# Second half's first normalisations on ScalarE, the opening steps in another order, seven more constant matrix products

**Profile.** One profiled execution on the slowest core, in us unless ns is written; L12 is line 12 of the kernel. 1 busy time (PEld: TensorE's weight loads), 2 busy tenths in 40 slices (PEclk: granted clock), 3 DMA queues, 4 the chain that ended last, 5 costly groups with the idle time before them and its releaser, 6 DMA issues.

```text
span 303.6 us, 4378 instructions
## 1 busy us (share of the span) xinstructions
PE 291.7 (96%) x1573; PEld 194.3 (64%) x1573; DVE 175.8 (58%) x270; ACT 118.4 (39%) x197; POOL 159.2 (52%) x184
## 2 busy tenths in 40 slices
PE   6888989999999999999999999989999999999995
PEld 4785547665565657556565655646577888788784
DVE  3784796565725784684545745678887622333303
ACT  1552345453634132444635535223045730146500
POOL 4878259995391311155474284630467585047650
PEclk9795899999999999999999999999999999999999
DMA  7999618108000212010110011210020000200003
GB/s 256 328 286 208 101 35 124 33 1 121 2 0 2 69 36 71 0 35 13 37 35 26 2 35 38 69 35 2 0 69 1 3 1 32 73 35 0 0 2 138
DMA packets 11749, 17.86 MB, mean 59 GB/s; under 512 B 848, under 2 KB 6224, under 8 KB 11728
## 3 DMA queue, kind: packets, MB, share of 16 engines
q1 hardware_dynamic: 6624, 12.49, 12.7%
q0 software_dynamic: 4960, 4.98, 10.1%
q10 hardware_dynamic: 144, 0.12, 0.1%
HBM read 20.46 MB, written 2.10 MB: 74 GB/s over the span
## 4 chain that ended last, share of the span: by engine, by line
PE 85%; POOL 6%; DVE 4%; issue 2%; DMA 1%; ACT 1%; DVEq 0%; POOLq 0%
PE bank L593 15%; PE bank L594 15%; PE bank L690 15%; PE bank L561 8%; PE bank L563 8%; PE bank L562 8%; PE bank L652 5%; PE bank L624 3%; PE bank L630 2%; PE bank L555 2%; DMA early<-in_params 1%; PE bank L643 1%; PE bank L642 1%; PE bank L615 1%; POOL root L1079 1%
## 5 line engine op out<-in xcount | busy, mean ns | idle before, releaser
L1162 POOL TENSOR_TENSOR hidl<-hid,hidh 128x512 f16<-128x512 f32 x28 | 33.3, 1189 | 47.8 <-ACT hidh L756 47.6
L593 PE MATMUL bank<-xh,gatew 128*128 128x512 f16 (+1 forms) x136 | 45.5, 353 | 2.6 <-ACT XT L785 1.4
L594 PE MATMUL bank<-xl,gatew 128*128 128x512 f16 (+1 forms) x136 | 45.4, 353 | 0.0
L593 PE MATMUL bank<-xh,upw 128*128 128x512 f16 (+1 forms) x136 | 44.8, 348 | 0.0
L594 PE MATMUL bank<-xl,upw 128*128 128x512 f16 (+1 forms) x136 | 44.8, 348 | 0.0
L690 PE MATMUL bank<-downw,hidh 128*128 128x512 f16 x112 | 42.5, 380 | 0.0
L690 PE MATMUL bank<-downw,hidl 128*128 128x512 f16 x112 | 42.4, 379 | 0.0
L1168 POOL TENSOR_TENSOR actl<-hid,acth 128x512 fp32r<-128x512 f32 (+1 forms) x22 | 28.7, 1307 | 25.9 <-ACT acth L763 25.7
L1079 POOL TENSOR_TENSOR root<-var,powers 128x4 f32<-128x4 f32 (+1 forms) x25 | 23.6, 949 | 23.5 <-DVE var L942 19.9
L830 ACT ACTIVATE silu<-bank,early 128x512 f32<-128x512 f32 x28 | 19.2, 687 | 41.1 <-PE bank L594 41.1
L1011 DVE SCALAR_TENSOR_TENSOR hid<-bank,early,silu 128x512 f32<-128x512 f32 x28 | 21.0, 751 | 19.8 <-PE bank L594 19.3
(11 more groups left out here) (158 smaller groups left out, 607.1 us busy)
## 6 DMA issues: line engine op xcount, KB each, us to landing
X<-in_x SPq DMA_DIRECT2D x8, 256.0 KB, 5.6
out_x<-X SPq DMA_DIRECT2D x8, 256.0 KB, 2.0
downw<-in_down POOLq DMA_DIRECT2D x2, 896.0 KB, 8.3
stage<-in_v SPq DMA_DIRECT2D x6, 256.0 KB, 2.6
stage<-in_mask SPq DMA_DIRECT2D x4, 256.0 KB, 7.0
upw<-in_up POOLq DMA_DIRECT2D x1, 1024.0 KB, 11.9
gatew<-in_gate POOLq DMA_DIRECT2D x1, 1024.0 KB, 12.5
stage<-in_weight SPq DMA_DIRECT2D x4, 256.0 KB, 2.6
```

The source lines that it names most:

```text
L593: pe.matmul(bank_of(key)[:, c], w, xh[b][:, k, c], start=(k == 0), stop=False)
L594: mm = pe.matmul(bank_of(key)[:, c], w, xl[b][:, k, c], start=False, stop=(k == KT - 1))
L1162: pool.tensor_tensor(hidl[:, n % FT, :], hid[:, n % UNITS, :], hidh[:, n % FT, :], ALU.subtract).then_inc(hid_lo, 1)
```

**Starting point.**

- time, median of 3 runs (lowest to highest): 305.38 us (305.12 to 306.18)
- the profiled execution's own time / its span: 305.49 us / 303.6 us
- TensorE matmul (PE) busy: 291.7 us, 96% of the span
- GpSimd (POOL) busy: 159.2 us, 52%
- VectorE (DVE) busy: 175.8 us, 58%
- ScalarE (ACT) busy: 118.4 us, 39%
- granted TensorE clock, mean: 0.977
- TensorE busy in 60 to 200 us: 140.0 of 140 us
- TensorE busy in 0 to 40 us: 32.4 of 40 us

**Reference program.**

```python
# layer 0
xn = layernorm(x)                      # over the 512 numbers of a token
h  = xn @ Win.T + bin                  # 64 numbers a token, then 4 small blocks of scan and MLP
a  = small_network(h) @ Wout.T + bout
hidden = silu(xn @ gate.T * gate_s) * (xn @ up.T * up_s)   # 1,792 wide, codes are -1, 0, 1
x  = x + a + hidden @ down.T * down_s
# layer 1: layernorm again, a block-masked product, a low-rank gated MLP, both added to x
```

**Change tried.** Layer 0's normalisations of the second half go from VectorE to ScalarE as `root * x + (-mean * root)`; the negated mean comes from VectorE and its product with the root from GpSimd. In the prologue the first two roots and the first load of codes come ahead of `seed 0`; the centring of the rows and of `win` moves into the prologue; the other loads move. SyncE waits for the first load of codes before it issues the remaining loads (W1, the broadcast rows, the masks). The constant products that TensorE runs at the start go from 11 to 15, and three more stand ahead of the first product of block 0. All places in the list are set anew.

```diff
-    place(W2_AT, [[("rows",), ("centre", "win")], [("centre", "w2")]])
+    place(W2_AT, [[("centre", "w2")]])
...
-PROLOGUE = ((("seed", 0), ("stats", 0), ("stats", 1), ("norm", 0), ("seed", 1), ("norm", 1), ("stats", 2)),
-            (("xt", 0), ("codes", 0), ("load", 0), ("norm", 2), ("seed", 2), ("stats", 3), ("grow", 0)),
+PROLOGUE = ((("stats", 0), ("stats", 1), ("load", 0), ("norm", 0), ("seed", 0), ("stats", 2), ("norm", 1), ("seed", 1)),
+            (("xt", 0), ("codes", 0), ("norm", 2), ("seed", 2), ("stats", 3), ("grow", 0)),
             (("xt", 1), ("codes", 1), ("first", 0, 0), ("norm", 3), ("load", 1), ("grow", 1)),
-            (("xt", 2), ("first", 0, 1), ("xcopy", 0), ("first", 1, 0), ("grow", 2), ("grow", 3)),
-            (("xt", 3), ("first", 1, 1), ("xcopy", 1), ("first", 2, 0), ("first", 2, 1), ("xcopy", 2),
+            (("xt", 2), ("rows", 0), ("first", 0, 1), ("xcopy", 0), ("first", 1, 0), ("grow", 2), ("grow", 3)),
+            (("xt", 3), ("centre", 0), ("first", 1, 1), ("xcopy", 1), ("first", 2, 0), ("first", 2, 1), ("xcopy", 2),
              ("first", 3, 0), ("first", 3, 1), ("xcopy", 3)))
...
-WARM = 11
+WARM = 15
+FILL = 3
...
-LOAD_AT = (0.2, 0, 7.1, 16.2)
-GROW_AT = (0, 0, 0.1, 0.5, 0.5, 0.5)
-LN_AT = (0.1, 1.1, 1.2, 1.4, 1.7, 4.1, 4.4, 5.0, 6.4)
+LOAD_AT = (1.8, 1.9, 15.7, 12.9)
+GROW_AT = (0, 0, 0, 0, 0.6, 0.8)
+LN_AT = (0, 0, 0, 0, 0.4, 2.2, 4.7, 6.7, 8.4)
...
-XT_AT = (4.5, 6.6, 8.9, 9.3)
-XCOPY_AT = (7.5, 8.0, 9.1, 9.9)
+XT_AT = (4.3, 5.8, 8.0, 9.5)
+XCOPY_AT = (5.3, 7.4, 8.7, 10.0)
...
+            sp.wait_ge(codes_in[0], 16)
             for n in range(FIRST_LOADS, NSTAGE):
                 load(n)
...
+            def constants():
+                pe.matmul(banks[0][:], onesr[:], onesr[:, 0:1].to_broadcast([P, D]), start=True, stop=True)
...
+                    if (t, f) == (0, 0):
+                        for _ in range(FILL):
+                            constants()
...
+                if kind == "norm" and step[1:3] == (0, 1):
+                    t = step[3]
+                    act.wait_ge(nmr_ready, 1)
+                    wait_full(act, ("xt", 0, t))
+                    act.activation(XN[:, t, :], X[:, TPB + t, :], ACT.Identity, bias=nmr[:, 1, t:t + 1],
+                                   scale=root[NBLK][:, t:t + 1]).then_inc(xn_act, 1)
...
+                    if step[1:3] == (0, 1):
+                        emit(dve.tensor_scalar(nmr[:, 0, :], mv[:, :, 0], -1.0, None, ALU.mult), neg_ready, hold=False)
...
+                    if step[1:3] == (0, 1):
+                        pool.wait_ge(neg_ready, 1)
+                        pool.wait_ge(root_ready[NBLK], rooted[NBLK])
+                        pool.tensor_tensor(nmr[:, 1, :], nmr[:, 0, :], root[NBLK][:], ALU.mult).then_inc(nmr_ready, 1)
```

More of the change, by code:

```diff
@@ L163, in build_order @@
                       "codes": [("cast", "gate", t), ("cast", "up", t)], "seed": [("seed", t)],
-                      "first": [("first", t, *f)], "load": [("load", t)], "grow": [("grow", t)]}.get(kind, [(kind, 0, t)])
+                      "first": [("first", t, *f)], "rows": [("rows",)], "centre": [("centre", "win")], "load": [("load", t)], "grow": [("grow", t)]}.get(kind, [(kind, 0, t)])
     order.append(("decay",))
@@ L186 @@
 U1_AT = 85
-LOAD_AT = (0.2, 0, 7.1, 16.2)
-GROW_AT = (0, 0, 0.1, 0.5, 0.5, 0.5)
-LN_AT = (0.1, 1.1, 1.2, 1.4, 1.7, 4.1, 4.4, 5.0, 6.4)
-TABLE_AT = (5.3, 7.8, 8.1, 13.3)
-XT_AT = (4.5, 6.6, 8.9, 9.3)
-XCOPY_AT = (7.5, 8.0, 9.1, 9.9)
[L193 to L206, removed]
+LOAD_AT = (1.8, 1.9, 15.7, 12.9)
+GROW_AT = (0, 0, 0, 0, 0.6, 0.8)
+LN_AT = (0, 0, 0, 0, 0.4, 2.2, 4.7, 6.7, 8.4)
+TABLE_AT = (5.1, 5.4, 6.1, 10.4)
+XT_AT = (4.3, 5.8, 8.0, 9.5)
@@ new lines @@
+XCOPY_AT = (5.3, 7.4, 8.7, 10.0)
+W1_AT = (5.8, 7.4)
+W2_AT = (8.6,)
+WOUT_AT = (32.2,)
+XBIAS_AT = (22.6, 29.3)
+MASK_AT = (33.1, 37.8, 39.5, 41.3, 42.4)
+U1_CAST_AT = (45.3,)
+V1_AT = (48.1, 52.0, 56.9, 60.1, 65.6, 68.0)
+U2_AT = (73.0, 73.8, 75.3)
+CHAIN_AT = ((1.6, 5.3, 7.5, 7.5, 10.1, 11.4, 13.4, 14.2, 15.2, 17.4, 19.2, 21.4, 21.5, 26.1, 27.3, 28.9, 30.2, 32.6, 34.6, 35.5, 37.2, 37.9, 41.6, 44.4, 45.5, 45.8, 47.7, 50.0, 51.2, 53.7, 55.4, 58.2, 59.1, 61.0, 62.4, 63.7, 66.1, 69.6, 72.0, 73.1, 74.6, 75.5), (12.3, 14.4, 15.7, 16.3, 18.1, 19.6, 23.3, 24.5, 26.1, 27.3, 29.3, 31.3, 32.4, 35.0, 37.3, 38.6, 38.7, 41.5, 42.0, 44.7, 46.0, 46.0, 50.3, 52.9, 53.6, 54.6, 55.1, 58.3, 60.2, 61.3, 64.2, 66.7, 68.6, 69.5, 72.8, 74.4, 75.3, 76.1, 78.2, 78.7, 82.0, 82.5))
@@ L209, in place_psum @@
+WMASK_AT = (67.6, 69.3, 75.7, 75.9)
+W_AT = (82.3, 83.1, 85.4, 87.1)
+LN1_AT = ((76.0, 76.1, 76.1, 76.9, 76.9, 78.0, 78.4, 78.4, 78.4, 80.2, 81.0, 81.3, 82.1), (82.0, 86.3, 87.4, 90.0, 90.1, 91.6, 92.9, 93.4, 94.6, 95.5, 96.4, 97.7, 98.8))
+YBIAS_AT = ((99.7, 103.0, 104.8, 108.7), (111.4, 116.1, 128.2, 128.7))
+V2_AT = (88.4,)
 def place_psum(order):
@@ L322, in two_layers @@
         st = sb("st", [P, TPB, 6])
+        nmr = sb("nmr", [P, 2, TPB])
         mv = sb("mv", [P, TPB, 2])
@@ L409, in two_layers @@
         low_ready = [sem(f"low_ready{b}") for b in range(NBLK)]
+        xn_act, nmr_ready, neg_ready = sem("xn_act"), sem("nmr_ready"), sem("neg_ready")
         row_ready, ones_ready = sem("row_ready"), sem("ones_ready")
@@ L595, in gate_up @@
                 return mm
+            def constants():
+                pe.matmul(banks[0][:], onesr[:], onesr[:, 0:1].to_broadcast([P, D]), start=True, stop=True)
             pe.wait_ge(ones_ready, 1)
             for _ in range(WARM):
-                pe.matmul(banks[0][:], onesr[:], onesr[:, 0:1].to_broadcast([P, D]), start=True, stop=True)
+                constants()
             pe.wait_ge(prm_in, 16)
@@ L604, in _ @@
                 if kind in ("xt", "yt"):
-                    layer = 0 if kind == "xt" else 1
-                    transpose_tile(step, xn_ready, (layer * NBLK + step[1]) * TPB + step[2] + 1)
+                    if step[0:2] == ("xt", 1):
+                        transpose_tile(step, xn_act, step[2] + 1)
+                    else:
+                        layer = 0 if kind == "xt" else 1
+                        transpose_tile(step, xn_ready, (layer + step[1]) * TPB + step[2] + 1)
                 elif kind == "win":
@@ L772, in _ @@
                 kind = step[0]
-                if kind == "xt":
+                if kind == "norm" and step[1:3] == (0, 1):
[4 more added lines that the diff above has]
+                                   scale=root[NBLK][:, t:t + 1]).then_inc(xn_act, 1)
+                elif kind == "xt":
                     _, b, t = step
@@ L893, in _ @@
                     n = b * TPB + t
+                    if (layer, b) == (0, 1):
+                        continue
                     dve.wait_ge(root_ready[NBLK], t + 1 if (layer, b) == (0, 0) else
@@ L1140, in _ @@
                 elif kind == "root":
+                    if step[1:3] == (1, 0):
+                        pool.wait_ge(xn_act, TPB)
                     inverse_root(NBLK, *step[3:])
+                    if step[1:3] == (0, 1):
+                        pool.wait_ge(neg_ready, 1)
+                        pool.wait_ge(root_ready[NBLK], rooted[NBLK])
+                        pool.tensor_tensor(nmr[:, 1, :], nmr[:, 0, :], root[NBLK][:], ALU.mult).then_inc(nmr_ready, 1)
                 elif kind == "ln":
@@ L1148, in _ @@
                         n = b * TPB + t
-                        pool.wait_ge(xn_ready, n + 1)
+                        if b == 0:
+                            pool.wait_ge(xn_ready, n + 1)
+                        else:
+                            pool.wait_ge(xn_act, t + 1)
                         pool.tensor_tensor(X[:, n, :], X[:, n, :], bc[:, BOUT, :],
@@ L1156, in _ @@
                         link(pool.tensor_tensor(bias[:, 0, :], bias[:, 0, :], bias[:, 1, :], ALU.add))
-                    pool.wait_ge(xn_ready, NBLK * TPB + n + 1)
+                    pool.wait_ge(xn_ready, TPB + n + 1)
                     pool.tensor_tensor(X[:, n, :], X[:, n, :], bias[:, 0, :], ALU.add).then_inc(y_biased, 1)
```

**Effect.** The edit saved 1.7% of the run time.

The changed kernel takes 300.29 us (300.07 to 300.45, four runs) against 305.44 us before (305.12 to 306.18, four runs): a ratio of 0.9827, 95% interval 0.9808 to 0.9847. The profiled execution took 300.16 us, its span is 298.4 us; before it was 303.6 us.

A forecast was written before the change was run, and what follows sets the result against it. TensorE, busy without a break from 60 to 200 us, was taken as the bound, so time gained at its start should reach the end. Gains of 6.3 us, less about 0.5 us given back, led to 299.6 us, range 297 to 303.5.

The forecast's parts named there:

- The wait for the centring: Ahead of the input projection on TensorE: the 1.15 us wait for VectorE's centring should go, gaining 1.1 us.
- The projection: Input projection of the first half, 32 products in 4.87 us under a falling clock: should keep its clock, gaining 1.3 us.
- three terms: Block 2: gate and up at about 1.75 us each (about 2.5 together), transpose's wait (1.0), transposes at full clock (0.4).
- the transpose's wait: First transpose of the second half, between block 2's gate and up: two thirds of its 1.50 us wait should go, 1.0 us.
- The give-back: About 0.5 us lost to the longer GpSimd queue ahead of the fourth root and to the extra constant products.
- What the forecast feared: Big code loads land after TensorE asks for block 6; 4 us wait, 4 us at half clock: 307.5 us; slower 0.06.

**Why the prediction was right.**

The forecast was 299.6 us, in a range of 297 to 303.5; measured were 300.29 us, a gain of 5.1 us (ratio 0.9827, 0.9808 to 0.9847) where 5.8 us were forecast.

**The main cause is the place of one small operation in GpSimd's queue: the inverse root for the second half's normalisation.** Before, it stood behind the growth of the tables and one subtraction of 1.15 us and ran at 28.44 us; TensorE's first transpose of the second half started at 30.65 us, and at 30.57 us even where TensorE came to it 4.6 us earlier. In the changed kernel the root runs at 23.46 us and the transpose at 25.84 us. Put back alone, it took 4.1 of the 5.1 us with it (304.38 us, and a wait of 4.50 us on TensorE). The other part is that TensorE gets there early and at full clock, which moving the centrings of the rows and of the input weights `win` ahead of the input projection brought. Alone they bring nothing (306.34 us, ratio 1.0014, 0.9998 to 1.0030), because TensorE then waits 6.07 us for the same root; root and centrings together, in the kernel before and with nothing else of the change, took 299.71 us (ratio 0.9802, 0.9782 to 0.9823), the whole gain. The root alone, in the kernel before, gave 299.41, 301.30, 303.92 and 304.60 us in four executions: its place can bring the whole gain without the centrings, but did not in each. The fastest had a mean granted clock of 1.000 and the slowest 0.983; that the clock decides it is not shown, since the two between, 2.6 us apart, both had 0.989.

**The sum, term by term.** From the start of the projection to the end of block 2's up, the steps came out close to what was forecast. The wait for the centring went and the projection starts 1.2 us earlier (20.67 to 19.48; forecast 1.1). The projection took 1.19 us less (4.87 to 3.68; forecast 1.3, since 3.52 us, a length from the chain of waits, had been set against 4.87 us from the timeline). Block 2 with the transpose between its gate and up took 8.63 us before (25.53 to 34.16) and takes 4.92 us now (23.20 to 28.12): 3.7 us less, forecast 3.9 us in three terms. Of these the transpose's wait shrank from 1.50 to 0.75 us, by half and not by two thirds. Together 6.0 us (34.16 to 28.12 us), forecast 6.3.

**Where the step was wrong though the sum was right.** The prediction set the terms side by side and gave the transpose's wait 1.0 us, two thirds of the 1.50 us that the profile showed. That wait was only what was left over: the root held the transpose at 30.65 us, and everything saved ahead of it on TensorE would have turned into more of the same wait, as the centrings alone showed. The chain of waits of the kernel before said so, since it ran through GpSimd up to the root. The terms add up only because the change moved the root by 5.0 us, further than the 4.0 us that TensorE saved ahead of the transpose (1.2 at the projection's start, 1.1 in it, 1.7 in block 2's gate). The prediction named the root's move, but not that it had to be that long; in this the sum was lucky.

**The give-back was mis-sized.** Forecast were 0.5 us for the extra constant products and the longer GpSimd queue ahead of the prologue's fourth root. Without the seven extra products the kernel took 300.12 us, the same time, though the clock in 9 to 13 us was then 0.62 and not 1.00; the fourth root came 1.0 us later (13.05, not 12.02 us), but the last product of the prologue only 0.15 us later (19.45, not 19.30 us). What was really given back came later. By the gate of block 4 the kernel was 7.5 us ahead, 1.5 us more than after block 2, because a wait of 1.36 us for a copy by ScalarE, which the prediction had passed over, went too. In the timeline of TensorE of the kernel before it is this line:

```profile
40.01 0.39 PE L593 MATMUL bank<-xh,gatew 128*128 128x512 f16 x1 [1.36 <-ACT XT L785]
```

Then 1.8 us were lost by the up of block 5: TensorE waited 0.47 us for ScalarE's last normalised tile at 37.03 us and 0.92 us for VectorE at 40.30 us. TensorE had become earlier than the work of the small network on VectorE, and that work had become longer: its two scans took 2.60 us, and 1.39 us both before and with root and centrings alone moved, where TensorE did not wait for it.

**What the forecast feared did not come.** The big loads of codes, issued at 29.5 to 31.4 us where before they were issued at 18.1 to 23.5 us, made TensorE wait for no code; block 6's gate ran at 42.97 us without a gap. What they may have cost is told under the hardware: one addition on VectorE took 1.26 us while they were issued, and 0.42 us before.

**What carries no part of the gain.** Normalisation on ScalarE, the first root ahead of the seed, the moved loads and the new places are all absent from the kernel at 299.71 us. They help and hurt in parts: by the gate of block 4 the changed kernel is 2.1 us ahead of that one (32.50 against 34.57 us), at the up of block 5 only 0.2 us (41.25 against 41.47 us). As a whole they brought nothing that the runs show, and which of them does what was not tried.

**What stays open.** Why the clock fell under the projection before: a wait of 0.89 us ahead of it was followed by a fallen clock with the root alone moved, and one of the same length was not, with the centrings put back into the changed kernel, so the wait's length does not settle it. Why the root alone gave times 5 us apart is open too.

**What to carry to other kernels.**

Before adding up waits on the busiest engine, follow the chain of waits through the others: a wait that looks like 1.5 us may hide a fixed start time behind it, and then every other saving ahead of it is worth nothing until that start moves. A short operation that releases the busiest engine belongs ahead of long work on its own engine that nobody needs yet; try the two or three moves alone and together, since a change of many parts may owe all its gain to two. Products that only keep the clock up brought nothing here (300.12 us without, 300.29 us with them), in a stretch where the chain of waits ran through GpSimd and VectorE.

**What the hardware showed that I had not expected.**

VectorE's time for one and the same addition (128x256, both inputs in SBUF) depended on what GpSimd did. It took 0.42 us before and with the root put back into the changed kernel, when GpSimd stood idle; 1.26 us in the changed kernel, while GpSimd issued two loads; and 3.13 us in the changed kernel with the centrings put back, from 31.42 to 34.55 us, while GpSimd ran two subtractions of 128x512 and a product of 128x256 one behind the other. A cast of 128x512 within SBUF took 1.36 instead of 0.43 us next to such subtractions, while the normalisation `lno`, which reads PSUM, took its 0.69 us beside them. From the timelines of VectorE and of GpSimd of the kernel before, where GpSimd was idle for 5.81 us up to 37.43 us:

```profile
36.62 0.42 DVE L496 TENSOR_TENSOR rot<-rot,rot_t 128x256 f32<-128x256 f32 x1
...
42.45 1.39 DVE L971 TENSOR_TENSOR_SCAN uscan<-rad,scan,ymini 128x256 f32<-128x256 f32 x2
```

```profile
37.43 1.16 POOL L1162 TENSOR_TENSOR hidl<-hid,hidh 128x512 f16<-128x512 f32 x1 [5.81 <-ACT hidh L756]
```

And the timeline of VectorE of the changed kernel:

```profile
29.91 1.26 DVE L499 TENSOR_TENSOR rot<-rot,rot_t 128x256 f32<-128x256 f32 x1
31.20 0.69 DVE L976 TENSOR_TENSOR lno<-bank,root 128x512 f32<-128x512 f32 x1
...
32.65 1.36 DVE L1024 CAST W1h<-stage 128x512 fp32r<-128x512 f32 x1
...
36.69 2.60 DVE L996 TENSOR_TENSOR_SCAN uscan<-rad,scan,ymini 128x256 f32<-128x256 f32 x2
```

The Trainium skill, "SBUF — State Buffer", section "Who interferes with whom", says that a VectorE instruction with two SBUF inputs contends with a GpSimd instruction that reads SBUF, and that issue order decides who blocks. The rows with the subtractions agree: the subtractions began at 31.39 us, the addition at 31.42 us, and its 0.42 us became 3.13 us. For the 1.26 us beside the loads no row shows the reason. No run here took the two engines apart on purpose, so the cause of these lengths is read from the traces and not shown by an experiment.

The granted clock outlasted idle time more than once: with the root put back into the changed kernel, TensorE stood idle for 4.50 us and the clock of 25 to 30 us was still 1.00; it was 0.66 in 30 to 35 us, when work had begun again. With the centrings alone moved it was 0.94 in 25 to 30 us, in which no product ran, and 0.50 in 30 to 35 us.
